# Three groups of gathers under way at once in place of two, in a graph layer's kernel

## The edit

`FLYING` goes from 2 to 3. It is read at one place alone, in GpSimd's program (L640 and L642): before group b, GpSimd waits until group b - 3 has landed, where it waited for group b - 2. The six slots, the schedule of DVE and all the other waits are as they were.

```diff
@@ -26,7 +26,7 @@
 STEPS = 8
 GATHERS = 4
 SLOTS = 6
-FLYING = 2
+FLYING = 3
 KS = 64
 KM = 48
 SPAN = 1792
```

## The program it belongs to

```python
def _L0_gnn_ref(x, W, b, edge_index):
    src, dst = (edge_index[0], edge_index[1])
    x_i = x[dst]
    x_j = x[src]
    feat = jnp.concatenate([x_i, x_j - x_i], axis=-1)
    msg = feat @ W.T + b
    out = jax.ops.segment_max(msg, dst, num_segments=x.shape[0])
    return jnp.where(jnp.isfinite(out), out, 0.0)
...
h = jnp.maximum(_layernorm(x, axis=-1), 0.0)
x = x + _L0_gnn_ref(h, L0_gnn_W, L0_gnn_b, edge_index)
```

## The kernel as it stood

| what | before |
|---|---|
| median of 3 runs | 1018.01 us (1017.73 to 1020.77) |
| the profiled execution | 1017.11 us |
| its span | 1015.5 us |
| DVE busy | 868.7 us (86%) |
| GpSimd (POOL) busy | 744.8 us (73%) |
| ScalarE (ACT) busy | 578.5 us (57%) |
| TensorE (PE) busy | 570.0 us (56%) |
| mean granted clock of TensorE | 0.819 |

### Profiler output for the unedited kernel

The page is one execution under the profiler, slowest core; times in us unless marked ns, Lnnn a source line. Parts: engine busy times, 40 slices in busy tenths (PEclk is TensorE's granted clock), DMA queues, the critical chain, the costliest instruction groups (busy, mean ns, idle before and its releaser), DMA issues.

```text
span 1015.5 us, 8052 instructions
## 1 busy us (share of the span) xinstructions
PE 570.0 (56%) x2393; PEld 265.6 (26%) x2393; DVE 868.7 (86%) x1321; ACT 578.5 (57%) x255; POOL 744.8 (73%) x677
## 2 busy tenths in 40 slices
PE   2566960000000256766667667788888868776675
PEld 2543640000000122322222222233333333322223
DVE  7998898777777699898998999898999988786777
ACT  3775113000014999789596995848669777575400
POOL 1677878888887777777777777776677777776754
PEclk9798985555555578788788888799999998998987
DMA  8831122122124767566566577698898885688525
GB/s 258 201 79 22 57 86 75 52 80 73 54 82 146 218 214 237 173 215 196 182 216 191 179 258 253 219 303 297 284 314 312 325 278 198 211 211 211 151 89 160
DMA packets 64726, 186.78 MB, mean 184 GB/s; under 512 B 21046, under 2 KB 33828, under 8 KB 58139
## 3 DMA queue, kind: packets, MB, share of 16 engines
q1 hardware_dynamic: 43106, 142.23, 40.9%
q0 software_dynamic: 21392, 43.08, 17.8%
q10 hardware_dynamic: 184, 0.96, 0.3%
HBM read 129.90 MB, written 57.13 MB: 184 GB/s over the span
## 4 chain that ended last, share of the span: by engine, by line
POOL 29%; DVE 26%; issue 18%; DMA 14%; PE 10%; ACT 2%; SPq 0%; DVEq 0%; POOLq 0%; PEldq 0%
POOL rows L645 22%; PE ps L761 10%; DVE acc L1135 10%; DMA rows<-near_table,idx 6%; DMA running_max<-maxima 6%; DVE maxima L1082 6%; POOL ohs L617 4%; DVE hT L1098 3%; DVE hT L1093 3%; POOL hT L624 2%; DVE pos L852 2%; DMA ohs<-in_dst,begin_i 1%; DMA sorts_mem<-winners 1%; DVE hT L1193 1%; DVE ohs L1123 1%
## 5 line engine op out<-in xcount | busy, mean ns | idle before, releaser
L645 POOL DMA_INDIRECT rows<-near_table,idx x566 | 637.8, 1127 | 198.7 <-issue 156.1
L761 PE MATMUL ps<-ohs,near 128*128 128x481 bf16 x1443 | 351.4, 400 | 141.1 <-DVE acc L1135 125.9
L1135 DVE TENSOR_TENSOR acc<-ps,acc 128x1924 f32<-128x1924 f32 x192 | 337.1, 1779 | 23.0 <-PE ps L761 23.0
L1082 DVE SCALAR_TENSOR_TENSOR maxima<-maxima,fresh,rows 128x128 f32<-128x128 f32 x566 | 199.6, 353 | 97.3 <-DMA rows<-near_table,idx 76.7
L761 PEld LDWEIGHTS ps<-ohs,near 128*128 128x128 bf16 x1443 | 143.4, 105 | 348.7 <-DVE acc L1135 133.8
L524 ACT ACTIVATE ohs<-ohs,neg_l 128x6272 bf16<-128x6272 bf16 x25 | 138.0, 5519 | 142.3 <-DMA ohs<-winners 142.3
L517 ACT ACTIVATE hT<-k,off 128x2400 bf16<-128x2400 int16 x49 | 108.9, 2281 | 154.8 <-DVE hT L1093 136.1
L526 ACT ACTIVATE ohs<-ohs 128x6272 bf16<-128x6272 bf16 x25 | 135.8, 5431 | 0.8
L761 PE MATMUL ps<-sorts_mem,near 128*128 128x481 bf16 x468 | 112.9, 397 | 40.7 <-DVE acc L1135 36.6
L747 PE MATMUL ps<-flags,ones 128*128 128x8 f32 x2 | 0.6, 356 | 203.9 <-DVE spare L1111 203.9
L617 POOL DMA_INDIRECT ohs<-src_pad,start_i x49 | 54.7, 1116 | 35.0 <-DVE start_i L865 20.6
(11 more groups left out here) (162 smaller groups left out, 493.1 us busy)
## 6 DMA issues: line engine op xcount, KB each, us to landing
ohs<-winners SPq DMA_DIRECT2D x37, 1568.0 KB, 8.0
running_max<-maxima SPq DMA_DIRECT2D x94, 512.0 KB
sorts_mem<-winners SPq DMA_DIRECT2D x12, 1568.0 KB
rows<-near_table,idx POOLq DMA_INDIRECT x566, 3.7
acc<-in_x SPq DMA_DIRECT2D x6, 512.0 KB, 7.1
near_table<-acc SPq DMA_DIRECT2D x12, 256.0 KB, 4.1
base<-in_x SPq DMA_DIRECT2D x1, 2744.0 KB
out_x<-hT SPq DMA_DIRECT2D x12, 224.0 KB
```

The lines of the kernel that those rows point to most:

```text
L645: nc.gpsimd.indirect_dma_start(rows[:, n % (SLOTS * GATHERS), :], None, near_table[:, :], bass.IndirectOffsetOnAxis(idx[:, n:n + 1], 0)).t ...
L761: last = nc.tensor.matmul(bank(4 * (n % 2) + c - UNITS[r][0])[:, 0:CHUNK], near[:, t, part, :], oh[t % OHS][:, at:at + CHUNK], start=part ...
L1082: V.scalar_tensor_tensor(run_at(n + 1), run_at(n), fresh[:, n:n + 1], rows[:, n % (SLOTS * GATHERS), :], ALU.add, ALU.max).then_inc(chain, 1)
L1135: V.tensor_tensor(into, found, into, ALU.max).then_inc(max_done, 1)
```

## Forecast, written ahead of the run

The prediction took DVE and GpSimd to bound the kernel in turns, and counted only 3 us of landing waits between 700 and 820 us: 1018.0 - 3 = 1015.0 us, 8 times in 10 between 1010.0 and 1019.5.

## Measured

Faster: a run takes 1.3% less time than it did.

The kernel with three groups under way took 1005.07 us (median of 9 executions, 1001.30 to 1007.38), beside 1017.61 us before (10 executions): a ratio of 0.987, 95% interval 0.9851 to 0.9888, or 13.2 us less. The forecast was 1015.0 us in a range from 1010.0 to 1019.5.

What follows compares the result with a forecast made beforehand.

Steps and rivals of the forecast that it cites:

- GpSimd and DVE bound the kernel in turns: Where the change acts, the vector engine (DVE) and GpSimd were each taken to limit the kernel by turns; no size.
- from 820 us on GpSimd issues back to back: From 820 us on: landing wait only 0.6 us, DVE waits 31.2 us for gathers, GpSimd's 1.25 us per gather unchanged.
- GpSimd waited 17.9 us for landings: Whole run: GpSimd idle 17.9 us because an earlier group had not landed, the wait relaxed; most of it buys nothing.
- the row beside it: Whole run: 24.7 us of GpSimd idle for DVE, the wait keeping it at most six groups ahead, said to stay.
- a group issued earlier only fills its slots sooner: Between 320 and 700 us DVE and TensorE lead, so the wait becomes one for DVE; no gain counted.
- only 3 are on the path: From 700 to 820 us: 3 of 5.5 us in 6 landing waits counted as gain.
- no other stretch gives anything: Outside 700 to 820 us nothing counted, including none of 8.1 us of landing waits between 320 and 600 us.
- The chain of waits before: From 700 to 820 us it runs along GpSimd and passes over landings into the next issue, so waits can count there.
- a lead buys nothing while the slots are full: Most of the 17.9 us buys nothing: between 320 and 700 us earlier groups only fill slots and then wait for DVE.
- landings grow, and stores and loads come late: Up to 12 gathers share queues 90% busy: some landings grow, stores of the maxima delay DVE; nothing put in the sum.
- the worst case: Busy stretch: late stores of maxima and one-hot loads cost TensorE and DVE 3 us or more, 1021.5 us; slower by over 0.3%: 0.10.

## Review

### Why the prediction was wrong

The main cause of the measured 13.2 us is that GpSimd, which issues the gathers, reaches the end of its list 13.7 us earlier (last gather at 968.6 us in place of 982.3 us), because it no longer stops for late landings. It stopped for them 23.9 us before the change. With three groups under way no landing stops it any more, only full slots do, 13.4 us in all and none of that after 755 us. That the stalls are 13.4 us in place of 23.9 makes 10.5 us of the 13.7. Another 2.2 us are two gaps inside groups, with no releaser named, which with three groups under way are at most 0.45 us in every trace; the last 1 us is small differences of the gathers' own times. The end of the kernel follows the last gather by 33.2 to 34.3 us in the traces of all eight kernels that were run, whose spans lie 31.4 us apart.

Point by point:

- That GpSimd and DVE bound the kernel in turns, and that from 820 us on GpSimd issues back to back, limited by its own 1.25 us: right, but for 3.5 us of stalls there, of which the prediction saw none. With the change in this stretch alone the kernel took 1014.18 us, 3.1 us less.
- That GpSimd waited 17.9 us for landings: the size was off, in both directions. Of the 17.9 us, 24 x 0.30 = 7.2 us were the gap that stands before every gather. And 13.3 us more stood in the row beside it, 24.7 us in 38 gaps "for DVE" (24.7 - 38 x 0.30), which was taken for waits for a free slot and set down as unchanged. Counting DVE's steps shows the slot free 3.3 us or more ahead of each of the 24 stalls. With a seventh slot and two groups under way the kernel still took 1017.15 us, where true slot waits of 13 us would have given way.
- That between 320 and 700 us a group issued earlier only fills its slots sooner, and the wait becomes one for DVE: right. With the change in this stretch alone the time was 1017.71 us, a ratio of 0.9988 with 1 inside its interval. In the full change's trace GpSimd is only 4.2 us ahead at the 392nd gather, and 11.2 us of stalls on full slots stand there in place of 15.3 us on landings.
- That of 5.5 us of landing waits from 700 to 820 us only 3 are on the path, and that no other stretch gives anything: this is the step that failed. GpSimd gained 5.5 us of position in it (from 4.2 to 9.7 us), and the change made there alone saved 6.8 us. There the landings had kept GpSimd from its limit of six groups ahead of DVE, as in the early stretch, but the lead gained here was kept: DVE starts to starve at the end of it, and lead and time saved then go one for one (7.0 us of lead and 6.8 us saved with the change in this stretch alone). The chain of waits before, from which the prediction read this stretch, passes there over a landing after which GpSimd had stood only its usual 0.30 us, so it gave no price.
- That a lead buys nothing while the slots are full: this holds for the time at which it is gained, not for what it is worth. The groups that lie ready when DVE starts to outrun GpSimd are what DVE then lives on. With five groups ahead in place of six the kernel took 1008.07 us, 3.9 us more by the ratios, and with seven 1000.56 us, 5.9 us less; one group is 4 x 1.25 = 5 us of issue.
- That with more gathers in the queues landings grow, and stores and loads come late, was priced at nothing in the sum and at 1021.5 us in the worst case. Nothing was the right price. For the last gather of each group, with the landings of all six slots read from the semaphores, the median over groups 98 to 116 (about 700 to 820 us) was 5.96 us before and 5.91 us after, with the DMA engines 90% busy both times. DVE's wait for the stores of the maxima was 5.7 us in the whole run before and 4.9 us after.

Of the measured 13.2 us the sum had 3.0, all between 700 and 820 us. With the change in that stretch alone 6.8 us were saved, after it alone 3.1 us, before it alone 1.2 us, which leaves 2.1 us for the three together; each of these figures is known to about 2 us, so it is not shown that the stretches help each other. Behind the shortfall stand two misreadings: about half of the stalls carried another engine's name, and the ones of the middle stretch were discounted where they count in full.

The view of the gather line before and then after, 690 to 822 us, ends with the time to landing (minimum, median, maximum), and seems to say that landings grew:

```profile
DMA to landing us min/median/max: 2.9/4.9/7.2
```

```profile
DMA to landing us min/median/max: 2.4/5.9/6.6
```

But the view knows the landings of one slot of six alone, 16 gathers of some 88 each time. Over all slots the growth is not there (5.96 and 5.91 us above), and the other kernels' medians in these groups overlap: 5.97 to 6.03 us with two groups under way, 5.4 to 6.2 us with three.

The landings also show why two groups were too few. GpSimd issues a gather in 0.95 + 0.30 = 1.25 us. From the start of the last gather of group b - 2 to that of the first of group b it is five such steps, 5 x 1.25 = 6.25 us, where no gather of the running maxima stands between. GpSimd started again 0.76 us after the landing that it had waited for, so a landing that takes more than 6.25 - 0.76 = 5.5 us stops it. Landings took up to 8.41 us before: that one, of a gather that started at 913.84 us, made the longest stall of the list, 8.41 - 5.5 = 2.9 us. Waiting for group b - 3 gives 9 x 1.25 - 0.76 = 10.5 us, and the longest landing after was 8.2 us. The Trainium skill, page "DMA: Bandwidth & Descriptors", section "Anatomy of one DMA — SWDGE (gpsimd) path", gives a transfer that GpSimd issues as about 2.0 us plus its bytes over 436 GB/s, an estimate of 2.15 us for the 64 KB of one gather. The trace agrees with that as a floor only (least landing 2.4 us); it was the far side of the spread, from 5.5 us to almost four times the estimate, that stopped GpSimd.

### What to carry to other kernels

An engine that issues transfers with a lead doesn't show on the path while its lead lasts, and yet each stall of it counts in full from the last moment at which its slots were full. So look for the handover at which the consumer begins to starve, and judge the waits by where they stand to it: earlier than the last moment at which the slots were full they cost next to nothing here (1.2 us for 15.3 us of them, which can't be told from none), later they cost about one for one.

Where an engine waits for two things at once, count by the program which of them was met last. The name in the profile can be that of a neighbour released by the same event, in the chain of waits too, and each such row includes the usual gap between two instructions.

The number of transfers under way has to cover the longest landing, not the median. Beyond that the number of slots paid here (5.9 us for a seventh); four groups under way were not run, but in the four traces with three under way to the end no landing stopped GpSimd any more.

### What the runs showed of the hardware

Landings spread widely while other queues load the DMA engines. For the last gather (64 KB) of each of the first 133 of the 142 groups, with the landings read from the semaphores of all slots, they took 2.4 to 8.4 us before the change, with a median of 4.1 us, and of 6.0 us in groups 98 to 116, where the DMA engines were 90% busy. The profile's own line gives 3.7 us as the median and 7.6 us as the longest, from 94 gathers of one slot.

Twelve gathers under way in place of eight did not slow the landings in groups 98 to 116: the medians were 5.9 us with the full change and 5.4 to 6.2 us in the other kernels with three groups there, beside 6.0 us in every kernel with two. From group 117 on they lie between 4.3 and 5.4 us with two and between 4.5 and 7.0 us with three, and the longest of all, 11.8 us, came with three under way and seven slots. Whether the number under way does that is not shown.

GpSimd's own issue time was the same with two and with three groups under way: 0.947 us and 0.944 us in the median, with single instructions up to 4.8 and 5.0 us in both.
